# A routed expert layer: the second matrix's two halves side by side in one product, a sum on VectorE, and the tiles' numbers read in two loads

## The edit

The second matrix's high and low half are stored per block of 128 rows side by side (256 high columns, 256 low columns). One product of 512 columns takes the high hidden block against both, and one of 256 the low hidden block against the high half; the bias comes last. The 512 results hold two parts; ScalarE scales the first into the share's buffer, and VectorE adds the second, scaled, to it. TensorE reads four tiles' numbers before its first turn, and the other 16 behind hidden(1).

```diff
+        def split_half(e, m, r, f0=0, f1=FC):
+            if m == 0:
+                n = KC * DF // FC
+                return WE[:, bass.ds(e, 1), r, f0 * n:f1 * n].rearrange("p a n -> p (a n)")
+            return WE[:, bass.ds(e, 1), 2:4, :].rearrange("p a m n -> p (a m n)").rearrange(
+                "p (f r d) -> p f r d", f=FC, r=2)[:, f0:f1, r, :]
...
-        YB_ = [PS[:, 4 + q, 0:D] for q in range(2)]
+        YB_ = [PS[:, 4 + q, 0:2 * D] for q in range(2)]
...
-                    nc.scalar.activation(ysb[a % 2], YB_[a % 2], ACT.Identity, scale=csl[:, a:a + 1], bias=0.0
-                                         ).then_inc(s_ys, 1)
+                    nc.scalar.activation(ysb[a % 2], YB_[a % 2][:, 0:D], ACT.Identity, scale=csl[:, a:a + 1], bias=0.0
+                                         ).then_inc(s_yh, 1)
...
+                def second(ready, f, n):
+                    return WEb[:, bass.ds((NWS - ready) * (WEB // 2) + 2 * (2 * KC * DF + f * 2 * D), 2 * n)].bitcast(F16)
...
                 def outcome(a, ready):
                     if a >= 2:
                         pe.wait_ge(s_ys, a - 1)
-                    nc.tensor.matmul(YB_[a % 2], k2, b2p[:, bass.ds((NWS - ready) * (D // 2), D)], start=True, stop=False)
                     for f in range(FC):
                         if f % HF == 0:
                             pe.wait_ge(s_hl, 2 * a + f // HF + 1)
-                        for lhs, m in ((hh, 2), (hl, 2), (hh, 3)):
-                            last = nc.tensor.matmul(YB_[a % 2], lhs[a % 2][:, f, :], weights(ready, m, f * D, (f + 1) * D),
-                                                    start=False, stop=(f == FC - 1 and m == 3))
-                    last.then_inc(s_yd, 1)
+                        nc.tensor.matmul(YB_[a % 2], hh[a % 2][:, f, :], second(ready, f, 2 * D),
+                                         start=(f == 0), stop=False, skip_group_check=True)
+                        nc.tensor.matmul(YB_[a % 2][:, 0:D], hl[a % 2][:, f, :], second(ready, f, D),
+                                         start=False, stop=False, skip_group_check=True)
+                    nc.tensor.matmul(YB_[a % 2][:, 0:D], k2, b2p[:, bass.ds((NWS - ready) * (D // 2), D)], start=False,
+                                     stop=True, skip_group_check=True).then_inc(s_yd, 1)
...
-                _, er = nc.values_load_multi_w_load_instructions(
-                    ew[0:1, 0:NS], engines=[mybir.EngineType.PE], min_val=NWS - 2 * (E - 1), max_val=NWS)
+                er = []
+
+                def steps_in(a0, a1):
+                    _, v = nc.values_load_multi_w_load_instructions(
+                        ew[0:1, a0:a1], engines=[mybir.EngineType.PE], min_val=NWS - 2 * (E - 1), max_val=NWS)
+                    er.extend(v)
+
+                steps_in(0, 4)
                 pe.wait_ge(s_cs, 1)
                 turn(0)
                 turn(1)
                 hidden(0, er[0])
-                for a in range(NS):
+                turn(2)
+                hidden(1, er[1])
+
+                steps_in(4, NS)
+                outcome(0, er[0])
+                for a in range(1, NS):
...
+                def share_out(a):
+                    dve.wait_ge(s_yh, a + 1)
+                    nc.vector.scalar_tensor_tensor(out=ysb[a % 2], in0=YB_[a % 2][:, D:2 * D], scalar=csl[:, a:a + 1],
+                                                   in1=ysb[a % 2], op0=ALU.mult, op1=ALU.add).then_inc(s_ys, 1)
+
                 for a in range(NS):
                     for i in range(2):
                         bias(a, i, ex[a])
                     for i in range(2):
                         lows(a, i)
+                    if a > 0:
+                        share_out(a - 1)
                     if a + 2 < NS:
                         turned(a + 2)
                     if a + 1 < NS:
                         expert_in(a + 1)
+                share_out(NS - 1)
```

More of the change, by code:

```diff
@@ L1433, in pool_biases_low, with in_blocks @@
             nc.gpsimd.tensor_tensor(b2p[0:2, :], stg[0][0:2, :], b2p[0:2, :], ALU.subtract).then_inc(s_b2, 1)
+        def split_half(e, m, r, f0=0, f1=FC):
[4 more added lines that the diff above has]
+                "p (f r d) -> p f r d", f=FC, r=2)[:, f0:f1, r, :]
+        def in_blocks(raw, m, n=FC):
+            return raw if m == 0 else raw.rearrange("p (f d) -> p f d", f=n)
         def act_step_part(act, e, m, full, q):
@@ L1439, in act_step_part @@
             cs = slice(q * KC * DF // 2, (q + 1) * KC * DF // 2)
-            ins = nc.scalar.activation(WE[:, bass.ds(e, 1), 2 * m, cs].rearrange("p a n -> p (a n)"),
-                                       stg[(m + 1) % 2][:, cs], ACT.Copy, scale=WS)
+            ins = nc.scalar.activation(split_half(e, m, 0, q * FC // 2, (q + 1) * FC // 2),
+                                       in_blocks(stg[(m + 1) % 2][:, cs], m, FC // 2), ACT.Copy, scale=WS)
             if q == 1:
@@ L1448, in dve_step_low @@
             dve.sem_inc(s_lb, 1)
-            hi, lo = (WE[:, bass.ds(e, 1), 2 * m + r, :].rearrange("p a n -> p (a n)") for r in range(2))
-            nc.vector.scalar_tensor_tensor(out=lo, in0=raw, scalar=WS, in1=hi, op0=ALU.mult,
+            hi, lo = (split_half(e, m, r) for r in range(2))
+            nc.vector.scalar_tensor_tensor(out=lo, in0=in_blocks(raw, m), scalar=WS, in1=hi, op0=ALU.mult,
                                            op1=ALU.subtract).then_inc(s_wlo, 1)
@@ L1763, in flamingo @@
         s_yd = sem("expert_product_done")
+        s_yh = sem("expert_product_high_part_shared_out")
         s_ys = sem("expert_product_shared_out")
@@ L1835, in act_step @@
                     e, m = step_of(n)
-                    nc.scalar.activation(WE[:, e, 2 * m, :], raw, ACT.Copy, scale=WS).then_inc(s_whi, 1)
+                    nc.scalar.activation(split_half(e, m, 0), in_blocks(raw, m), ACT.Copy, scale=WS).then_inc(s_whi, 1)
                 for kc in range(KC):
```

## The computation

```python
logits = jnp.einsum('btd,de->bte', x, gate_w) + gate_b
scores = jax.nn.softmax(logits, axis=-1)
top2_scores, top2_idx = jax.lax.top_k(scores, 2)
...
h = jax.nn.relu(jnp.einsum('btd,edf->ebtf', x, w1) + b1[:, None, None, :])
y = jnp.einsum('ebtf,efd->ebtd', h, w2) + b2[:, None, None, :]
out = jnp.einsum('bte,ebtd->btd', comb, y)
```

## Baseline

| | before |
| --- | --- |
| time, median of 3 runs (lowest, highest) | 719.09 us (713.49, 724.48) |
| profiled execution: time, span | 722.39 us, 720.7 us |
| TensorE, VectorE, ScalarE, GpSimd busy | 535.5, 428.5, 301.7, 150.2 us |
| mean granted clock of TensorE | 0.861 of full speed |
| ScalarE's share, 128x256 out of PSUM (L1870) | 474 ns |
| VectorE's copy, 128x256 out of PSUM (L2107) | 424 ns |

### Its profile

One profiled execution on the slowest core, in us unless ns is written; L12 is line 12 of the kernel. 1 busy time (PEld: TensorE's weight loads), 2 busy tenths in 40 slices (PEclk: granted clock), 3 DMA queues, 4 the chain that ended last, 5 costly groups with the idle time before them and its releaser, 6 DMA issues. The chain is left out here.

```text
span 720.7 us, 16028 instructions
## 1 busy us (share of the span) xinstructions
PE 535.5 (74%) x5585; PEld 383.4 (53%) x5585; DVE 428.5 (59%) x892; ACT 301.7 (42%) x486; POOL 150.2 (21%) x184
## 2 busy tenths in 40 slices
PE   0482679888888885727557889898854299999994
PEld 0261346556555664613223556566534288888884
DVE  7724566556766665476743777675467673444441
ACT  1074234555456557103313576575634132332321
POOL 1200001111211121000037121112132223334332
PEclk9995969989999996767659799898965599999998
DMA  8030683445443550000073586965293002122210
GB/s 254 13 96 21 105 169 85 114 102 110 111 97 84 116 157 1 1 1 0 0 142 90 176 147 175 184 141 116 60 335 114 29 16 38 28 41 33 41 26 1
DMA packets 73249, 64.34 MB, mean 89 GB/s; under 512 B 33326, under 2 KB 65750, under 8 KB 73190
## 3 DMA queue, kind: packets, MB, share of 16 engines
q1 hardware_dynamic: 61816, 41.78, 25.5%
q0 software_dynamic: 8224, 21.06, 11.2%
q10 hardware_dynamic: 3152, 0.71, 0.6%
HBM read 48.59 MB, written 15.92 MB: 90 GB/s over the span
## 5 line engine op out<-in xcount | busy, mean ns | idle before, releaser
L456 PE MATMUL PS<-QS,KS 112*120 112x100 f16 (+2 forms) x896 | 93.9, 232 | 18.7 <-ACT PT L519 16.9
L456 PEld LDWEIGHTS PS<-QS,KS 112*120 112x120 f16 (+2 forms) x896 | 83.2, 146 | 45.1 <-ACT PT L519 23.8
L567 DVE CUSTOM_DVE_ANT_0 PS<-PS,maskv 100x461 f32<-100x461 f32 x128 | 80.5, 648 | 14.1 <-PE PS L425 13.0
L570 DVE TENSOR_REDUCE mx<-PS 100x1 f32<-100x361 f32 x128 | 63.6, 529 | 40.7 <-PE PS L428 39.7
L519 ACT ACTIVATE PT<-PS 120x400 f32<-120x400 f32 (+1 forms) x128 | 63.1, 502 | 39.9 <-PE PS L456 37.9
L519 ACT ACTIVATE PT<-PS,ctxb 120x400 f32<-120x400 f32 (+1 forms) x96 | 56.8, 592 | 45.7 <-PE PS L456 44.1
L1946 PE MATMUL PS<-aT,WE 128*128 128x128 f16 x960 | 75.1, 225 | 0.2
L1946 PEld LDWEIGHTS PS<-aT,WE 128*128 x960 | 66.5, 100 | 7.5 <-issue 1.7
L425 PE MATMUL PS<-KS,QS 65*100 65x461 f16 x128 | 49.9, 393 | 13.7 <-DVE mx L567 13.0
L771 POOL TENSOR_SCALAR_AFFINE_SELECT PT<-PT 100x400 f32<-100x400 f32 x32 | 17.7, 552 | 189.3 <-ACT PT L519 189.3
L1961 PE MATMUL PS<-WE,hidden_high 128*128 x320 | 55.6, 273 | 1.3 <-DVE hidden_low L2123 1.3
(11 more groups left out here) (300 smaller groups left out, 1076.4 us busy)
## 6 DMA issues: line engine op xcount, KB each, us to landing
share<-in_L_ffn_w_dram POOLq DMA_DIRECT2D x13, 1024.0 KB, 7.1
k_scratch<-share SPq DMA_DIRECT2D x32, 180.5 KB, 2.7
KS<-k_scratch SPq DMA_DIRECT2D x32, 180.5 KB, 3.8
KS<-k_scratch SPq DMA_DIRECT2D x64, 90.2 KB, 5.4
QS<-q_scratch SPq DMA_DIRECT2D x64, 50.0 KB, 2.6
v_scratch<-xn SPq DMA_DIRECT2D x8, 385.7 KB
values_staged<-v_scratch SPq DMA_DIRECT2D x8, 385.7 KB
WE<-in_L_ffn_w_dram POOLq DMA_DIRECT2D x2, 1024.0 KB, 8.7
```

Of the source, the lines that this page charges most:

```text
L456: last = nc.tensor.matmul(bank[0:kn, i * T:(i + 1) * T], KS[p][:, h, k0:k0 + kn], QS[p][:, h, :], start=True, stop=True)
L567: nc.vector.tensor_tensor_reduce(rows, rows, maskv[:, :], 1.0, -BIG, ALU.add, ALU.max, mx[p][:, h:h + 1]).then_inc(s_smf, 1)
L570: nc.vector.tensor_reduce(mx[p][:, h:h + 1], sm_bank[h % 2][0:T, 0:TC], X, ALU.max).then_inc(s_smf, 1)
```

## Expected

The prediction took the experts' stage, the last 150 us, as bound by TensorE at 6.88 us per tile. Products about 0; 719 + 2 (split load) + 4 (sum on loop) + 0.6 (last tile), rounded to 725 us; range 716 to 732.

## On the chip

Slower: a run takes 1.3% more time than it did.

The changed kernel takes 726.13 us (median of 10 runs) beside 717.17 us of the kernel before in the same comparison: ratio 1.0127, 95% interval 1.0081 to 1.0174. That is some 9 us slower, within the 2% band and inside the range of the prediction.

A forecast was written before the change was run, and what follows sets the result against it.

The forecast's parts named there:

- The wide products gain about 0.: Outcome products on TensorE: columns set the pace and stay the same; only instructions and weight loads fall, gain about 0.
- Four microseconds for the sum on the loop.: Path from outcome to next gathered rows: VectorE's sum delays each share 0.6 us; 14 tiles charged 0.3 us each, 4 us.
- The split load loses 2 us.: Start of experts' stage: four loads free 3.4 us, the other 16, some 5.8 us, delay the first outcome; net 2 us lost.
- The last tile adds 0.6 us.: End of the experts' stage: VectorE's sum and a hop make the last tile's share 0.6 us later.
- The strongest way to the other side: Counter-case: 16 loads run while queued products are worked off, loop keeps slack, start's 3.4 us saving stays: 716 us.

## Afterwards

### Why the prediction was right, and where only its sum was

The forecast was 725 us (716 to 732), 6 us slower; measured were 726.1 us against 717.2, 9 us slower. The main cause of the loss is VectorE's sum in the path from an outcome to the next gathered rows: the changed kernel with one load took 724.77 us, and the same kernel without the sum 717.08 us, beside 718.09 us of the kernel before. That is 7.7 us of the 9; the other 1.3 go with the split load and are not resolved. The direction and the mechanism were as forecast; two terms were off. Term by term 0 + 4.6 + 2 = 6.6 us were forecast for the products, the sum and the split load, and 0 + 7.7 + 1.3 = 9.0 us measured.

**"The wide products gain about 0." This step failed.** It was argued from the outcome by itself: 24 products of 256 columns in 2.62 us, 109 ns each, as many columns as after. That is true, and an outcome of eight blocks still takes 2.6 us in the changed kernel. But the tile is more than the outcome. The 48 hidden products of 128 columns run at 59 ns each straight behind an outcome in the changed kernel (2.84 us) and at about 83 ns (3.9 to 4.0 us, in both kernels, at full granted clock) behind a wait, or where the rows came only just in time. A tile had 77 pairs of weight load and product and has 69 now. 77 x 83 ns = 6.4 us and 69 x 83 ns = 5.7 us are what a tile took, 6.37 and 5.71 us, in the two kernels with the gathers issued early and no waits. So a tile without waits looks paced by how fast its pairs are handed over, not by its columns: in the wide products, which last longer than their hand-over, the queue gets ahead, and the short products behind them use the lead up. The saving of 0.66 us per tile is measured; the pacing by pairs is inferred from these counts, and no run varied the pairs alone. The Trainium skill ("TensorE: Matmul & The Clock Gate", section "Back-to-back issue gap") gives about 81 ns per pair at 128 columns, and the trace agrees, with 83. For 512 columns it gives about 131 ns, and there the measurement decides: a product of 512 and one of 256 columns together took 0.32 us, the columns' own time.

**Why that gain did not show.** TensorE cannot use it. A wait empties the queue, so that the tile behind it runs at 83 ns per pair again and then at the outcome's columns, 7.0 to 7.1 us at full clock. The next rows can't be turned before they are there, and the path to them (the "loop": the outcome's end, share, scatter, gather, rows) starts 0.2 us behind that tile's end. Two tiles so take 7.0 + 0.2 + 6.0 = 13.2 us without the sum and 7.0 + 0.2 + 7.0 = 14.2 us with it (13.22 and 14.15 us in the changed kernel with one load, without and with the sum), and what a tile could do alone doesn't enter. In the kernel before, the loop took no less than 6.05 us and a tile 6.45, so most gathers were just in time; with the products shorter, the loop binds in nearly every second tile, and without the sum the time came out where it had been (717.08 against 718.09 us). So the forecast's 0 for this term came true in the change as it stands, but by luck: not because the products gain nothing, but because the loop takes the gain away.

**"Four microseconds for the sum on the loop." The mechanism was right, the size was not.** The delay was put at 0.6 us per tile and 0.3 us of it was charged to each of 14, with 0.6 us for the last: 4.6 us. The loop was read as 6.9 us, as long as a tile; but that was one tile, whose gather took 3.72 us from issue to landed rows. In the same trace an outcome that ended at 614.93 us had its loop done at 620.98, 6.05 us later, so there was some slack. The sum takes 0.50 us and is followed by something not foreseen: with the wide products the gather is often issued while VectorE makes the low halves, and its issue then takes 1.45 us instead of 0.98. Together the loop is 1.0 us longer (7.0 against 6.0 us) in those tiles, and it costs 7.7 us with the wide products. A sum put on the kernel before alone left every gather's issue in the tiles at 0.98 us and cost 2.3 us of the stage (0.3% of the whole time, -0.1 to 0.8%), half the forecast.

**"The split load loses 2 us." Right at the place.** The first outcome came 2.0 us later, and with its lower clock the next turn 3.5 us later; the pause of 5.7 us was forecast as 5.8. Over the whole kernel the two loads alone cost 0.4% (0 to 0.8%); in the trace the tiles behind the pause took 6.77 us instead of 6.91, which gave 2.2 us back.

**"The last tile adds 0.6 us."** From the start of ScalarE's last share, right behind the last outcome (711.65 us before, 714.04 after), to the end of the span: 9.05 us before, 9.56 us after, 0.5 us more.

The strongest way to the other side was that the 16 loads would hide behind products already queued and leave the 3.4 us of the start. They don't: TensorE did no product for 5.7 us.

### What to carry to other kernels

Before a cheaper stage is booked as a gain, follow its output: if a gather or a store queued behind it feeds a later tile, the loop sets the pace, and every operation added to that path is paid while the saved engine time is not. Here moving each gather ahead of one scatter was worth more than the change itself cost (704.56 us for the changed kernel with it, against 726), and only then did the wider products pay. And where products are short, count instruction pairs as well as columns, over the whole tile and not in one part of it.

### What the runs showed of the hardware

GpSimd's issue of a gather took longer when it began while VectorE's hidden_low (the making of the low halves) was under way. In the timeline of the changed kernel (start us, us, engine, line, operation), once beside the operation with both inputs in SBUF and once beside one that reads PSUM:

```profile
601.00 1.47 DVE L2152 SCALAR_TENSOR_TENSOR hidden_low<-aall,hidden_high 128x512 f16<-128x512 f32 x2
601.09 1.45 POOL L1818 DMA_INDIRECT gathered<-rows_scratch,slot_tokens  x1 [0.30 <-issue]
...
606.76 0.98 POOL L1818 DMA_INDIRECT gathered<-rows_scratch,slot_tokens  x1 [0.30 <-issue]
607.07 0.69 DVE L2143 TENSOR_TENSOR aall<-PS,b1c 128x512 f32<-128x512 f32 x1 [1.80 <-PE PS L1963]
```

The issue ends about when the two operations do. In the changed kernel seven issues of gathers in the tiles began 0.1 to 0.4 us after a hidden_low, and took 1.1 to 1.5 us; the others took 0.98 to 1.00 us. It goes with which of the two began first: with one load and without the sum, issues that began 0.1 to 0.5 us ahead of a hidden_low stayed at 0.98 us although the two overlapped by up to 0.9 us. The Trainium skill ("SBUF — State Buffer", section "Who interferes with whom") states that a VectorE instruction with two SBUF inputs contends with a GpSimd instruction that reads SBUF; a gather's issue reads slot_tokens, and the trace agrees, with 1.45 against 0.98 us, though no run isolated it.

The clock fell behind some of the waits. Granted clock in stretches of the changed kernel (us, busy time and count by engine, then PEclk):

```profile
582.00:587.00 5.00, 5.00 (x68) 4.19 (x66) 3.13 (x6) 2.00 (x4) 2.56 (x2) 1.00 0.15 14
587.00:589.00 2.00, 0.89 (x7) 0.36 (x4) 0.84 (x2) 0.47 (x1) 0.42 (x1) 1.00 0.46 104
589.00:595.00 6.00, 5.67 (x55) 5.02 (x56) 1.42 (x3) 1.01 (x2) 2.56 (x2) 0.72 0.14 30
```

TensorE stood for 1.42 us before 589.30, and in the stretch behind it the grant was 0.72, a part of it at 1.2 instead of 2.4 GHz; the 48 hidden products took 4.83 us there instead of 4.0. Three of the eight waits, the longest (1.42, 1.61 and 1.99 us), were followed by such a tile (4.83, 4.82 and 4.73 us), 2.4 us in all; the other five, such as that before 604.41, weren't. Waits of the same length need not end alike: of 1.55 us each, the one in the kernel before had a grant of 0.67 behind it, the one with VectorE's pass alone 1.00. Reading a number from SBUF into a register of TensorE cost about 0.36 us, 5.73 us for 16, with no product running meanwhile.
